# Norms that turn the centred rows and spread the root by TensorE, and an attention layer in another order

**Trace summary.** The page is one execution under the profiler, slowest core; times in us unless marked ns, Lnnn a source line. Parts: engine busy times, 40 slices in busy tenths (PEclk is TensorE's granted clock), DMA queues, the critical chain, the costliest instruction groups (busy, mean ns, idle before and its releaser), DMA issues.

```text
span 273.1 us, 4887 instructions; the slowest of 8 cores (272.3 to 273.1 us)
## 1 busy us (share of the span) xinstructions
PE 255.4 (94%) x1706; PEld 177.2 (65%) x1706; DVE 170.8 (63%) x526; ACT 179.8 (66%) x542; POOL 81.0 (30%) x143
## 2 busy tenths in 40 slices
PE   8989889999999989799999999999999999999996
PEld 4557465686777866357854874587458745874684
DVE  2553545435453546799379848974896589549863
ACT  2454534577775753479568956895688678766963
POOL 1230313134130300372047105610561056106700
DMA  5999995031444000000051006000600060000000
GB/s 91 287 319 357 297 327 202 0 94 64 154 156 155 2 0 2 0 1 1 2 179 55 2 0 219 18 0 1 230 5 0 4 233 0 2 1 0 2 0 10
DMA packets 4779, 23.72 MB, mean 87 GB/s; under 512 B 914, under 2 KB 1939, under 8 KB 3220
## 3 DMA queue, kind: packets, MB, share of 16 engines
q1 hardware_dynamic: 4756, 23.42, 26.3%
HBM read 23.36 MB, written 0.07 MB: 86 GB/s over the span
## 4 chain that ended last, share of the span: by engine, by line
PE 67%; DVE 16%; ACT 9%; issue 4%; POOL 3%; DMA 1%; SPq 0%; DVEq 0%; ACTq 0%
PE ps L492 8%; PE ps L548 6%; PE ps L520 6%; PE ps L295 5%; PE ps L482 4%; PE ps L498 4%; PE ps L621 4%; PE ps L377 3%; PE ps L337 3%; PE ps L381 3%; POOL ln_r L1117 3%; PE ps L289 3%; PE ps L533 2%; PE ps L557 2%; ACT L660 2%
## 5 line engine op out<-in xcount | busy, mean ns | idle before, releaser
L295 PE MATMUL ps<-zeros_h 128*128 128x512 bf16 x146 | 42.0, 391 | 1.0 <-DVE zeros_h L900 1.0
L1174 POOL TENSOR_TENSOR wf<-wf 128x512 f32<-128x512 f32 (+1 forms) x30 | 31.7, 1056 | 3.5 <-DVE wf L1005 2.6
L1169 POOL TENSOR_SCALAR ss<-ss 128x4 f32<-128x4 f32 (+1 forms) x24 | 5.6, 233 | 81.7 <-DVE ss L1003 81.7
L548 PE MATMUL ps<-pt,w 128*128 128x128 f32 x192 | 25.0, 278 | 0.0
L1117 POOL TENSOR_TENSOR ln_r<-mv,minus_half 128x1 f32<-128x1 f32 x17 | 9.5, 561 | 50.3 <-DVE mv L844 50.3
L492 PE MATMUL ps<-wvo,xs 128*128 128x512 f32 x48 | 24.2, 606 | 0.0
L548 PEld LDWEIGHTS ps<-pt,w 128*128 128x128 f32 x192 | 22.8, 192 | 1.1 <-DVE pt L1035 1.1
L996 DVE TENSOR_TENSOR wf<-ps,tabs 128x512 f32<-128x512 f32 x36 | 23.0, 678 | 0.0
L885 DVE TENSOR_TENSOR yy<-act,ps 128x128 f32<-128x128 f32 x16 | 4.6, 288 | 27.7 <-ACT act L669 19.6
L1020 DVE TENSOR_REDUCE ps<-ps 128x2 f32<-128x256 f32 x48 | 18.3, 425 | 5.1 <-PE ps L520 5.1
L482 PE MATMUL ps<-w,xs 128*128 128x512 f32 x36 | 19.0, 610 | 2.0 <-DVE wf L1005 2.0
(11 more groups left out here) (210 smaller groups left out, 590.5 us busy)
## 6 DMA issues: line engine op xcount, KB each, us to landing
w<-in_w_dram SPq DMA_DIRECT2D x6, 1557.0 KB, 8.4
wf<-in_wf_dram SPq DMA_DIRECT2D x6, 1024.0 KB, 6.0
w<-in_w_dram SPq DMA_DIRECT2D x7, 768.0 KB, 14.1
w<-in_w_dram SPq DMA_DIRECT2D x1, 512.0 KB, 6.0
qks<-in_qk_scale_dram SPq DMA_DIRECT2D x1, 384.0 KB, 20.4
cst<-in_consts_dram SPq DMA_DIRECT2D x1, 320.0 KB, 7.2
gn_scale<-in_gn_scale_dram SPq DMA_DIRECT2D x1, 192.0 KB, 15.5
w<-in_w_dram SPq DMA_DIRECT2D x2, 64.0 KB, 3.0
```

The source lines that it names most:

```text
L295: pe.matmul(ps[bank][:, 0:128 * parts].rearrange("p (h t) -> p h t", h=parts), zeros_h[:, :], zeros_h[:, :].unsqueeze(1).to_broadcast([128 ...
L548: m = pe.matmul(ps[0][:, 0:S], v3[:, 4 * t + h, :], pt3[t % 2][:, h, :], start=False, stop=(t == QUADS - 1 and h == 3))
L1174: pool.tensor_tensor(a, a, b[:, :, ::-1, :], ALU.add).then_inc(by("added", of), 1)
```

**Timings so far.**

- time, median of 3 runs: 275.24 us (275.03 to 275.43)
- profiled execution, its own time: 275.19 us
- its span, slowest core: 273.1 us (all cores 272.3 to 273.1)
- granted TensorE clock, all cores: 1.0
- busy: TensorE, VectorE, ScalarE, GpSimd: 255.4, 170.8, 179.8, 81.0 us
- chain that ended last: PE, DVE, ACT, issue, POOL: 67%, 16%, 9%, 4%, 3%

**Computes.**

```python
# 8 blocks of linear attention, features 128, tokens 128
Q, K = fmap(x @ Wq[i] + bq[i]), fmap(x @ Wk[i] + bk[i])       # elu + 1
V = Q * KV * (1 / (Q * Ksum + EPS))                           # KV, Ksum: sums over the tokens
x = _ln(gelu(V @ Wo[i] + bo[i]) + x, ln1_s[i], ln1_b[i])      # first norm of the block
x = _ln(gelu(gelu(x @ W1[i] + b1[i]) @ W2[i] + b2[i]) + x, ln2_s[i], ln2_b[i])   # second norm
# one gated attention over a context, behind a norm of its own
# 6 layers: 16 heads of 64, window 32
for i in range(6):
    x = attn_layer(shift_tokens(x), ...) + x    # normalised and rotated q, k; softmax; out @ Wo
    x = ffn_layer(shift_tokens(x), ...) + x     # norm, a * gelu(gate), product
```

**Patch.**

- A block's norm: the addition also gives the sum of each row; ScalarE centres the rows as sum minus 128 times the value, TensorE turns them at once into bank 4, VectorE multiplies them by the scale. The root of each token is spread over a bank by a product with `identn` (-1/128 on the diagonal), and one multiplication gives the normed features without the shift.
- The shift is put in as products of the weights with the shift vector in the banks of keys, queries, values and hidden chunks, and is added by GpSimd (`xb`) for the residual.
- Folds: two a block in blocks 2 to 7 instead of three in blocks 4 to 7; fewer products of zeros in those places; the loads of blocks 4 to 7's weights are issued behind those of the folds.
- Layers: TensorE's, ScalarE's, VectorE's and GpSimd's lists are put in another order.

```diff
-FILL_START, FILL_XN, FILL_V0, FILL_V, FILL_LN = 7, 2, 4, 4, 7
-FILL_FOLD = 2, 0, 2
-FILL_LN1 = 5
+FILL_START, FILL_XN, FILL_V0, FILL_V, FILL_LN = 7, 2, 4, 4, 4
 FILL_QF, FILL_LOGW, FILL_CT, FILL_GN, FILL_LOC = 1, 2, 1, 5, 3
-WARM_GN, WARM_LOC = 1, 1
+WARM_GN, WARM_LOC, FILL_FIRST = 2, 1, 1
...
-FOLD_FROM, FOLD_SLOTS, FOLD_BANKS = 4, 2, [(6, 7), (0, 2), (6, 7)]
+FOLD_FROM, FOLD_SLOTS, FOLD_BANKS = 2, 2, (6, 7)
 FOLDS = 2 * LAYERS
+FIRST_W1 = 4
...
+            def turn_centred(ln):
+                own = ln in (LN_IN, LN_CTX)
+                if own:
+                    pe.wait_ge(sem("xc_ready"), 1 if ln == LN_IN else 2)
+                else:
+                    pe.wait_ge(sem("xc_sb"), ln)
+                if ln == LN_IN:
                     pe.wait_ge(sem("ident_made"), 2)
-                pe.transpose(ps[5][:, 0:S], xn[:, :], ident[:, :]).then_inc(sem("xnt_ps"), 1)
+                pe.transpose(ps[turn_bank(ln)][:, 0:S], xc[:, :], ident[:, :]).then_inc(sem("xct_ps"), 1)
+            def spread_root(ln):
+                own = ln in (LN_IN, LN_CTX)
+                pe.wait_ge(sem("xg_ready"), turned(ln))
+                if ln == ln_block(0, 0):
+                    pe.wait_ge(sem("identn_made"), 1)
+                if ln == LN_CTX:
+                    pe.wait_ge(sem("ln_rstd_act"), 1)
+                else:
+                    pe.wait_ge(sem("ln_rstd"), ln + 1)
+                pe.matmul(ps[turn_bank(ln)][:, ROOT_AT:ROOT_AT + S], ln_r[:, 0:1].to_broadcast([128, 128]), (ident if own else identn)[:, :],
+                          start=True, stop=True).then_inc(sem("xnt_ps"), 1)
...
+            def shifted(bank, n, k, at, start):
+                pe.matmul(ps[bank][:, 0:S], w1[:, n if k == 0 else n + 1, at:at + 128],
+                          par1[:, n, P_SHIFT[k]:P_SHIFT[k] + 1].to_broadcast([128, S]), start=start, stop=False)
...
+            def hidden_biases(n, chunks):
+                for c in chunks:
                     pe.matmul(ps[H_BANKS[c]][:, 0:S], ident[:, :], par1[:, n, P_F1 + c:P_F1 + c + 1].to_broadcast([128, S]),
                               start=True, stop=False)
+                    shifted(H_BANKS[c], n, 0, W_F1 + 128 * c, False)
...
                 for k, at in enumerate((W_K, W_Q)):
                     if n == 0 and k == 1:
                         pe.wait_ge(sem("w1_qv_in"), 16)
                     pe.matmul(ps[k][:, 0:S], w[:, at:at + D], xf[:, :], start=False, stop=True).then_inc(sem("kq_ps"), 1)
-                pe.matmul(ps[2][:, 0:S], w[:, W_V:W_V + D], xf[:, :], start=True, stop=True).then_inc(sem("v_ps"), 1)
-
-                pe.transpose(ps[4][:, 0:D], xf[:, :], ident[:, :]).then_inc(sem("res_ps"), 1)
-                if n == 0:
+                pe.matmul(ps[2][:, 0:S], w[:, W_V:W_V + D], xf[:, :], start=True, stop=(n == 0))
+                if n:
+                    pe.matmul(ps[2][:, 0:S], w[:, W_V:W_V + D], par1[:, n - 1, P_B2:P_B2 + 1].to_broadcast([128, S]),
+                              start=False, stop=True).then_inc(sem("v_ps"), 1)
+                else:
+                    pe.matmul(ps[4][:, 0:D], xf[:, :], ident[:, :], start=True, stop=True).then_inc(sem("v_ps"), 1)
                     pe.wait_ge(sem("rows0_in"), 16)
                     pe.wait_ge(sem("consts_made"), 3)
                 row_bias(ps[3][:, 0:D], R_BLOCK + RB * n, minus_row)
+                if n:
+                    pe.wait_ge(sem("xb_ready"), 2 * n)
+                    pe.transpose(ps[4][:, 0:D], xb[:, :], ident[:, :]).then_inc(sem("res_ps"), 1)
                 fold(n, 0, FILL_V if n else FILL_V0)
...
-                fold(n, 1, FILL_LN1)
                 if n == 0:
                     pe.wait_ge(sem("par_in"), 16)
+                    pe.wait_ge(sem("w1_in0"), 16)
+                hidden_biases(n, range(3))
                 pe.wait_ge(sem("act_sb"), 2 * n + 1)
                 row_bias(ps[3][:, 0:D], R_BLOCK + RB * n + D, ones_row)
-                hidden_biases(n, 0)
-                turn_norm(ln_block(n, 0))
-                hidden_biases(n, 1)
+                turn_centred(ln_block(n, 0))
+                hidden_biases(n, range(3, FC))
+                spread_root(ln_block(n, 0))
...
+                pe.wait_ge(sem("xb_ready"), 2 * n + 1)
+                pe.transpose(ps[4][:, 0:D], xb[:, :], ident[:, :]).then_inc(sem("res_ps"), 1)
                 if n == 0:
                     pe.wait_ge(sem("rows_in"), 16)
+                fold(n, 1, FILL_LN)
                 if n + 1 < BLOCKS:
+                    pe.wait_ge(sem(f"w1_in{n + 1}"), 16)
+                    shifted(0, n, 1, W_K, True)
+                    turn_centred(ln_block(n, 1))
+                    shifted(1, n, 1, W_Q, True)
+                    spread_root(ln_block(n, 1))
                     column_biases(n + 1)
-                fold(n, 2, FILL_LN)
-                if n + 1 < BLOCKS:
-                    turn_norm(ln_block(n, 1))
...
                 queries_keys(l, 1)
+                if l == 0:
+                    keep_clock(FILL_FIRST, 3)
+                values(l, 0)
                 queries_keys(l, 2)
-                values(l, 0)
                 values(l, 1)
+                turn_qk(l, 0)
                 masks(l, 0)
-                turn_qk(l, 0)
                 queries_keys(l, 3)
                 scores(l, 0)
                 values(l, 2)
@@ -578,14 +628,14 @@
                 masks(l, 1)
                 scores(l, 1)
                 turn_qk(l, 2)
-                values(l, 3)
+                residual(l)
                 masks(l, 2)
                 scores(l, 2)
                 turn_qk(l, 3)
+                masks(l, 3)
                 turn_p(l, 0)
-                masks(l, 3)
                 scores(l, 3)
-                residual(l)
+                values(l, 3)
...
+            def centre(n, k):
+                act.wait_ge(sem("yy_ready"), 2 * n + k + 1)
+                act.activation(xc[:, :], yy[:, :], ACT.Identity, bias=ysum[:, 0:1], scale=float(-D)).then_inc(sem("xc_sb"), 1)
...
                 first_squares(l, KQ_BANKS[1], Q_HEADS, "q0")
+                squares(l, 1)
                 logs(l, 0, K_HEADS, "k0")
-                squares(l, 1)
                 inverse_norms(l, 0, K_HEADS, "k0")
-                logs(l, 0, Q_HEADS, "q0")
+                fetch_v(l, 0)
                 squares(l, 2)
-                inverse_norms(l, 0, Q_HEADS, "q0")
-                fetch_v(l, 0)
-                fetch_v(l, 1)
                 fetch_qk(l, 0)
                 logs(l, 1, every, 1)
+                inverse_norms(l, 1, every, 1)
                 squares(l, 3)
-                inverse_norms(l, 1, every, 1)
+                fetch_v(l, 1)
                 logs(l, 2, every, 2)
+                logs(l, 0, Q_HEADS, "q0")
+                inverse_norms(l, 2, every, 2)
+                inverse_norms(l, 0, Q_HEADS, "q0")
                 fetch_v(l, 2)
-                inverse_norms(l, 2, every, 2)
                 fetch_qk(l, 1)
+                logs(l, 3, every, 3)
                 exps(l, 0)
-                logs(l, 3, every, 3)
                 inverse_norms(l, 3, every, 3)
...
+            def scaled_norm(ln, dst, scale, done):
+                dve.wait_ge(sem("xct_ps"), turned(ln))
+                if scale is None:
+                    ins = dve.tensor_copy(xg[:, :], ps[turn_bank(ln)][:, 0:S])
+                else:
+                    ins = dve.tensor_scalar(xg[:, :], ps[turn_bank(ln)][:, 0:S], scale, None, ALU.mult)
+                ins.then_inc(sem("xg_ready"), 1)
+                dve.wait_ge(sem("xnt_ps"), turned(ln))
+                dve.wait_ge(sem("xg_ready"), turned(ln))
+                dve.tensor_tensor(dst, xg[:, :], ps[turn_bank(ln)][:, ROOT_AT:ROOT_AT + S], ALU.mult).then_inc(done, 1)
...
-                    dve.wait_ge(sem("res_ps"), 2 * n + k + 1)
-                    st.mark(dve.tensor_tensor(yy[:, :], act1[:, :], ps[4][:, 0:D], ALU.add))
-                    st.settle()
+                    if n or k:
+                        dve.wait_ge(sem("res_ps"), 2 * n + k)
+                    dve.scalar_tensor_tensor(out=yy[:, :], in0=act1[:, :], scalar=1.0, in1=ps[4][:, 0:D], op0=ALU.mult,
+                                             op1=ALU.add, accum_out=ysum[:, 0:1]).then_inc(sem("yy_ready"), 1)
+                    dve.wait_ge(sem("yy_ready"), 2 * n + k + 1)
...
-                    layer_norm(ln_block(n, k), yy[:, :])
-                    c = P_S2 if k else P_S1
-                    turned_norm(ln_block(n, k), (xf if k else x1)[:, :], p[:, c:c + 1], p[:, c + 1:c + 2],
+                    variance(ln_block(n, k), yy[:, :])
+                    scaled_norm(ln_block(n, k), (xf if k else x1)[:, :], p[:, P_SCALE[k]:P_SCALE[k] + 1],
...
-                first_norms_and_rotation(l)
+                first_rotation(l, KQ_BANKS[0], K_HEADS, 1, "k0")
+                first_norms(l, K_HEADS, "k0")
+                first_rotation(l, KQ_BANKS[1], Q_HEADS, 0, "q0")
                 rotate(l, 1)
```

(116 more changed lines are left out.)

21 lines of the change are left out of this document (9 added, 12 removed).

**After the run.** The edit cost 6.4% of the run time.

| | before | after |
|---|---|---|
| time, median (4 runs each) | 275.34 us (275.03 to 276.07) | 293.0 us (292.82 to 297.26) |
| ratio | | 1.0637, 95% interval 1.0601 to 1.0674: slower |
| profiled execution, its span | 275.19, 273.1 us | 292.82, 291.0 us |
| spans of cores with a full clock | 272.3 to 273.1 us | 272.1 to 273.7 us |

A forecast was written before the change was run, and what follows sets the result against it. The blocks were taken as bound by one serial chain over VectorE, GpSimd, ScalarE and TensorE. Gains of 1.8, 0.8, 0.3 and 2.7 us sum to 5.6, rounded down a little for hand-overs: 269.8 us, range 266.5 to 273.8.

The forecast's parts named there:

- The layers: In each of six layers, moved value products, rotations and logarithms start first scores about 0.5 us earlier; 0.45 us each, 2.7 us.
- the first hole of a layer: TensorE's 0.76 us wait for a layer's first scores, into which products of the values were to be moved.
- The second norm of a block: From root to next block's first product: 0.8 us instead of 1.2; counted as 0.25 us, seven times, 1.8 us gained.
- The first norm of a block: Between output product and turning, six bias and shift products eat most gain; 0.1 us left, eight times, 0.8 us.
- The sum of this half: Everything ahead of the layers: 2.6 us gained in the blocks' two norms and 0.3 us before the gates.
- the norm before the gates: The norm ahead of the gates may give 0.3 us.
- The forecast's rival: Seven added products per block keep TensorE behind the root, 0.2 us lost in fifteen norms, exponentials no earlier; about 278 us; slower 0.10.

**Why the prediction was wrong.**

Forecast were 269.8 us; 293.0 us were measured. The main cause is TensorE's granted clock, which the forecast put at no change, without a reason: this is the step that failed first. At about 147 us in the trace, 6 us into the second layer, it falls from 1.0 to 0.81 on two cores and stays there, and they end at 290 to 291 us, while cores with a full clock end at 272.1 to 273.7 us. Every execution had two or more such cores. The layers' new order alone, put into the kernel before, gave 291.68 us with the same fall. With the change whole and only two products of a layer exchanged (the first values behind the second queries and keys, as before) the fall was gone and the kernel took 280.47 us. With one product of zeros between the two, which keeps TensorE equally busy, it was gone as well: 278.28 us. And with zeros as data of the value products, all else equal, it was gone: 278.8 us. What brings it in every execution is therefore the stretch of wide products of real data with nothing between them, and not the added products of the blocks: with those alone no core fell (281.58 us). The stretch is not the only way to it. The kernel before, which waits 0.30 us in it, fell in 2 of 26 executions, in one of them near the start (mean clock 0.817), and the layers alone fell in some executions within the first layer, by an estimate from their means.

The clock is not all. In executions of the change with zeros in the value products and no dip, the time was 274.76 and 274.87 us. So with a full clock the change is 0.5 us faster than the 275.3 us of before, and not 5.6: the forecast fails by its norms as well.

Point by point:

- The layers. Forecast: products of the values fill the first hole of a layer, the first scores start about 0.5 us earlier, and a layer gains 0.45 us. The size was near: the scores start 0.57 us earlier after the layer's first product (6.01 us instead of 6.58), and at a full clock a layer gains 0.66 us, 3.3 us in five. The hole was misread, which did no harm to the sum: the 0.76 us ahead of the first scores are idle time of the weight loads, while TensorE's products (queries and keys, 143.64 to 144.66 us) run through; what TensorE really waited for was 0.30 us, for the rotation of the first keys. What failed is what the step left out: the forecast took the hole for waste, but it stood between products of real data. Filling it cost 18 us on the cores that set the time.
- The second norm of a block. Forecast: 0.8 us behind the root instead of 1.2, of which 0.25 us are counted, seven times. In blocks 0 and 1, which have no fold ahead of the turning, the mechanism worked: the scaled rows were ready as the root ended, and 0.99 and 0.98 us stand behind it instead of 1.21, a gain of 0.22 us. From block 2 on nothing was gained, 1.19 us instead of 1.20 on a core with a full clock. There the fold and a shift product keep TensorE until 63.88 (the root ends at 64.28), so the scaled rows are ready 0.26 us after the root and not 0.1; the spreading product takes 0.49 us and not 0.4, and the hand-overs between the steps, 0.15 us together, were left out.
- The first norm of a block. Forecast: six bias and shift products keep TensorE from the turning and eat most of the gain, which leaves 0.1 us, eight times. The reason was right, the sign wrong: from the activation to the hidden products it is 3.29 us instead of 2.99. TensorE turns the rows only at 70.71 us, behind six bias and shift products and a row product; scaling, spreading and multiplying then follow one another, and the root, done at 70.86, waits.
- The sum of this half. 2.6 us of gain in the two norms and 0.3 us in the norm before the gates were forecast; up to the first layer 3.5 us were lost. Of these 2.0 us were lost over the blocks' norms, 0.7 ahead of them in block 0 and 0.8 behind the last block's second norm. With the norms changed and the layers as before, cores with a full clock took 275.2 to 276.1 us, 3 us more than before. The forecast's rival, by which the added products keep TensorE behind the root and each norm loses 0.2 us, was the better account of the first norms (0.3 us lost in each from block 2 on) and not of the second ones. What exactly makes up the 0.7 and the 0.8 us was not run.
- The forecast passed over the removed products of zeros. In block 0 TensorE now waits up to 1.78 us for weights ahead of the hidden biases, and behind the last fold 1.08 us, where it was 0.54; on some cores the clock then stays at 0.5 for up to 14 us (4 to 5 us of time). In the change this mostly hides behind the fall to 0.81; where both seem to meet on one pair of cores (means of 0.885 and 0.886) the time was 297.26 us. Without that fall it set the time: 280.47 us with two products of a layer exchanged, and 276.82 us with nine products of zeros put back in these two places as well, and then with a clock of 1.0 on every core.

What is left of that last kernel at a full clock, 276.82 against 275.3 us, is the loss ahead of the layers less what the layers keep: its first layer starts 4.2 us later than before (115.0 us instead of 110.8), and five layers give back 2.1. Open is why the fall comes to neighbours in pairs and why on some pairs and not on others. That it mostly waits for the second layer fits the rest: the first layer has a product of zeros ahead of its first values (116.71 us). But no run left that product out.

**What to carry to other kernels.**

Read the clock of all cores before any chain: if cores with a full clock end where they ended before, the time was lost to the clock and not to a longer chain, even if it was the order of instructions that brought the clock down. On eight cores a hole in TensorE's list between wide products of real data may be worth more than what fills it; if it has to be filled, try one short product of zeros there, which cost 0.2 us a layer here and saved 18 us (measured on another chip than the fall itself). And a product put in place of a filler is only free if it waits for nothing the filler did not wait for, and if nothing on the path stands behind it in the list.

**What the runs showed of the hardware.**

- A third value of the granted clock, 0.81, that starts within a layer and holds to the end (143 us), with TensorE's mean over the span at 0.907. It came in all 11 runs of the two kernels whose layers open with the unbroken stretch, and in none of 32 runs of the five that break it, feed it zeros or keep the old order (18 of them on the chip that ran the layers alone, 14 on a second one). The kernel before had it in 2 of its 26 executions beside the experiments.
- It depends on data: the same instructions with zeros as values kept 1.0 or dipped only to 0.975 on average.
- Behind the fall a core at 0.81 takes 143 us for what takes 125 us at a full clock, 14% more, less than the 23% that the clock alone would give (1.0 / 0.81).
- Ahead of the dips stood waits of TensorE of 1.08 us, or of 1.64 and 1.78 us; on some cores in some runs 3 to 14 us at 1.2 GHz (0.5) followed, although TensorE was busy again all the time (12.00 of 12 us on one core).
- A core's mean over the span tells the two apart: in the kept traces means of 0.975 to 0.994 were dips to 0.5, and 0.906 to 0.908 the fall to 0.81. Means from 0.885 to 0.964 in neighbouring pairs, in executions without a trace, are read as the fall too.
